# Two attention layers on one core: no mask ring, evenly spaced compares, centring on ScalarE, two groups of signs ahead, another order of the end

### What does this kernel compute?

```python
h = relu(layernorm(x))                         # x: 4096 x 128
H = h @ W_fc + b_fc                            # first layer, one head
scores = where(adj > 0, s_src[:, None] + s_dst[None, :], -1e9)
x = x + softmax(scores, axis=1) @ H            # adj: 4096 x 4096 int32, 64 MB
h = relu(layernorm(x))
h = (h @ W).reshape(4096, 4, 32)               # second layer, four heads
e = leaky_relu(si[:, :, None] + sj.T[None, :, :], 0.2)
attn = softmax(where(adj > 0, e, -9e15), axis=-1)
out = einsum('nhm,mhd->nhd', attn, h).reshape(4096, 128)
x = x + gamma * (out - mean(out)) * rsqrt(var(out) + 1e-5) + beta
```

### What was edited?

The ring and its copies are gone: TensorE reads the mask tile itself. The adjacency is staged in two buffers of a tile each instead of one, and the compares are spread at four to five a row tile in place of loops with two empty steps. ScalarE makes mean - x with the mean as bias, the relu has scale -1, and 1/sd is applied as the scale when the features leave PSUM. The per-head row terms si are stored in two halves, the first after tile 19, so that signs of groups 0, 1 and part of 2 and the mask passes of groups 0 and 1 stand inside the row loop. All row loops are unrolled. At the end seven of the eight x1 blocks are loaded ahead, into buffers of their own, the combination of the last unit is split in a positive and a negative half, and the final sums come after it.

```diff
+        stage_even = one.take(QUARTERS * QCOLS, I32, 4).rearrange("p (q n) -> p q n", q=QUARTERS)
+        stages = [stage_even, stage_odd]
 
...
-        slots = [slot0, slot_of(0), slot_of(two.at), slot_of(two.at + GT * CH)]
...
         two.at += 2 * GT * CH
         sib = [sib0, sib1]
...
-            with sp.Fori(1 + RAW_TILES, T) as t:
+            def load_tile(t):
+                n = t - RAW_TILES
                 for q in range(QUARTERS):
-                    sp.wait_ge(compared, (t - RAW_TILES) * 4 + (q - 3))
-                    sp.dma_start(stage[:, q, :], adj[ds(t, 1), q].rearrange("a p n -> (a p) n")).then_inc(adj_in[q], 16)
+                    if n >= 2:
+                        sp.wait_ge(compared, (n - 2) * QUARTERS + q + 1)
+                    sp.dma_start(stages[n % 2][:, q, :], adj[t, q]).then_inc(adj_in[n % 2][q], 16)
+            for t in range(1 + RAW_TILES, T - 4):
...
+                sp.wait_ge(si_sb, c + 1)
+                sp.dma_start(si_rows[2 * c:2 * c + 2].rearrange("c r i -> r c i"),
+                             siT.rearrange("r (c i) -> r c i", c=2)).then_inc(si_out, 16)
+            store_si(0)
+            load_tile(T - 4)
             sp.wait_ge(si_out, 16)
             load_si(0, 0)
-            sp.wait_ge(si_sb, 2)
-            sp.dma_start(si_rows[3], siT[:, 3 * P:4 * P]).then_inc(si_out, 16)
+            for t in range(T - 3, T):
+                load_tile(t)
+            store_si(1)
             sp.wait_ge(si_out, 32)
             load_si(0, 1)
...
-            for f in range(2):
+            for f in (0, 1, 2, 3, 4, 5, 7):
                 load_x1(f)
             for f in range(T // 4):
                 sp.wait_ge(final, f + 1)
                 sp.dma_start(out[:, 4 * f * D:4 * (f + 1) * D].rearrange("p (t d) -> p t d", t=4), y_of(f)).then_inc(out_done[f % 2], 16)
-                if f + 2 < T // 4 - 2:
-                    sp.wait_ge(out_done[f % 2], 16 * (f // 2 + 1))
-                    load_x1(f + 2)
-                elif f + 2 < T // 4:
-                    sp.wait_ge(x1_in[f % 2], 16 * (f // 2 + 1))
-                    load_x1(f + 2)
+                if f == 1:
+                    sp.wait_ge(out_done[0], 16)
+                    load_x1(6)
...
-            def tile_step(m, s):
...
-                if not (isinstance(m, int) and m == 0):
-                    relu(m - 1, 1 - s)
+            def centre(m, s):
                 act.wait_ge(var1, m + 1)
+                act.activation(hn[:, s], x1[:, s], ACT.Identity, bias=mv[:, 2:3], scale=-1.0).then_inc(hn1, 1)
                 act.activation(mv[:, 6:7], mv[:, 3:4], ACT.Sqrt, bias=eps[:, :]).then_inc(sd1, 1)
-                if not (isinstance(m, int) and m == 0):
-                    store_x1(m - 1, 1 - s)
-                    features(m - 1, 1 - s)
+            def tile_step(m):
+                if m:
+                    relu(m - 1, (m - 1) % 2)
+                centre(m, m % 2)
+                if m:
+                    store_x1(m - 1, (m - 1) % 2)
+                    features(m - 1, (m - 1) % 2)
...
-                act.activation(hT[:, s], psT[s][:, 0:D], ACT.Relu).then_inc(hT1, 1)
+                act.activation(hT[:, s], psT[s][:, 0:D], ACT.Relu, scale=-1.0).then_inc(hT1, 1)
 
             def features(m, s):
 
                 act.wait_ge(feat_ps, m + 1)
...
+                act.wait_ge(scale1, m + 1)
+                r = inverse1[:, s:s + 1]
+                act.activation(si[:, m, :], psF[s][:, D:D + H], ACT.Copy, scale=r)
+                act.activation(sj[:, m, :], psF[s][:, D + H:D + 2 * H], ACT.Copy, scale=r)
+                act.activation(hfeat[:, m, :, 0:HD], psF[s][:, 0:D].rearrange("p (h w) -> p h w", h=H), ACT.Copy, scale=r).then_inc(feat, 1)
+            for m in range(T):
+                tile_step(m)
+                if m == T // 2 + 3:
+                    si_to_sbuf(0)
+                if m == T - 7:
+                    act.wait_ge(sib_in[0], 16)
+                    act.wait_ge(compared, QUARTERS * (T - 1 - RAW_TILES))
+                if T - 7 <= m < T - 1:
+                    sign(0, 0, (m - (T - 7)) // 3, (m - (T - 7)) % 3)
             relu(T - 1, 1)
             features(T - 1, 1)
             store_x1(T - 1, 1)
+            act.wait_ge(rows_done, T)
+            sign(0, 0, 2, 0)
 
             act.wait_ge(arg1, 1)
             act.activation(bd.rearrange("p t k h -> p (t k h)"), bd.rearrange("p t k h -> p (t k h)"), ACT.Exp).then_inc(bd_ready, 1)
...
-            sign(0, 0, 0, 1)
             for b in range(2):
                 v_middle(0, b)
-            sign(0, 0, 0, 2)
-            hooks = v_hooks(0, [(2, v_high, 2), (2, v_high, 3), (4, v_middle, 2), (4, v_middle, 3)])
-            hooks[2].insert(0, lambda: act.wait_ge(si_out, 32))
-            unit(0, 0, hooks, done=((0, 0), (0, 1), (0, 2)))
+            unit(0, 0, v_hooks(0, [(2, v_high, 2), (2, v_high, 3), (4, v_middle, 2), (4, v_middle, 3)]),
+                 done=((0, 0), (0, 1), (0, 2), (1, 0), (1, 1), (1, 2), (2, 0)))
...
-            def rows(t, s, post):
-                pe.wait_ge(in_ring, t + 1)
-                if not (isinstance(t, int) and t < 2):
+            def rows(t, at):
+                s = t % 2
+                if t >= 2:
                     pe.wait_ge(rows_read, t - 1)
-                pe.nop(nofuse=True)
                 for j in range(T):
-                    if isinstance(t, int) and t == 0 and j % 8 == 0:
-                        pe.wait_ge(g_ready, j // 8 + 1)
+                    if j % (T // QUARTERS) == 0:
+                        q = j // (T // QUARTERS)
+                        if 1 <= t <= RAW_TILES:
+                            pe.wait_ge(raw_compared, (t - 1) * QUARTERS + q + 1)
+                        else:
+                            pe.wait_ge(compared, max(t - RAW_TILES, 0) * QUARTERS + q + 1)
+                        if t == 0:
+                            pe.wait_ge(g_ready, q + 1)
                         pe.nop(nofuse=True)
-                    ins = pe.matmul(acc[s][:, 0:G_COLS], ring[:, s, j].bitcast(FP8), G[:, j, :],
+                    ins = pe.matmul(acc[s][:, 0:G_COLS], mask[:, t, j, :].bitcast(FP8), G[:, j, :],
                                     start=(j == 0), stop=(j == T - 1))
...
+                    if j in at:
+                        at[j]()
                         pe.nop(nofuse=True)
                 ins.then_inc(rows_done, 1)
...
+            for t in range(2, T):
+                m = t - 2
+                at = {8: lambda m=m: turn(m, m % 2), 24: lambda m=m: features(m, m % 2)}
+                if t == T // 2 + 4:
+                    at[28] = lambda: turn_si(0)
+                if t == T - 1:
+                    at = {4: lambda m=m: turn(m, m % 2), 14: lambda m=m: features(m, m % 2), 26: lambda m=m: turn(m + 1, (m + 1) % 2)}
+                rows(t, at)
+            features(T - 2, 0)
+            turn(T - 1, 1)
+            features(T - 1, 1)
...
-                if not (isinstance(m, int) and m < 2):
+                if m >= 2:
                     dve.wait_ge(x1_plus, m - 1)
-                dve.scalar_tensor_tensor(x1[:, s], num[:, 0:D], mv[:, 1:2], tile_of(x_all, m), ALU.mult, ALU.add)
...
                 dve.bn_aggr(mv[:, 2:4], stats[:, 0, :]).then_inc(var1, 1)
                 between(3)
                 dve.wait_ge(sd1, m + 1)
-                dve.reciprocal(mv[:, 4:5], mv[:, 6:7])
-                dve.drain()
-                dve.tensor_scalar(hn[:, s], x1[:, s], mv[:, 2:3], mv[:, 4:5], ALU.subtract, ALU.mult).then_inc(hn1, 1)
+                if m >= 2:
+                    dve.wait_ge(feat, m - 1)
+                dve.reciprocal(inverse1[:, s:s + 1], mv[:, 6:7]).then_inc(scale1, 1)
...
+            compares = [piece for t in range(3, T) for piece in (raw_work(t) if t <= RAW_TILES else stage_work(t))]
+            upto = [0] + [min(len(compares), QUARTERS * (m + 1) + max(0, m - 2) // 2) for m in range(T)]
+            for m in range(T):
+                rows_out(m, parts(compares[upto[m]:upto[m + 1]]))
+                if m == T - 6:
+                    dve.wait_ge(feat, 2 * GT)
+                    for g in range(2):
+                        dve.tensor_scalar(nsj_begun[:, g:g + 1], sj[:, g * GT + GT - 1, 0:1], -1.0, None, ALU.mult)
+                    dve.drain()
+                    sign(0, 0, 0)
+                elif m == T - 5:
+                    sign(0, 0, 1)
+                elif m == T - 3:
+                    mask_pass(0, 0, 0)
+            mask_pass(0, 0, 1)
 
             dve.wait_ge(h_ones, T)
             dve.wait_ge(feat, T)
...
+                    if not (begun and g < 2):
+                        mask_pass(h, c, g)
                     for hook in early.get(g, ()):
                         hook()
                     if g + 1 < GROUPS:
-                        sign(h, c, g + 1)
+                        if not (begun and g == 0):
+                            sign(h, c, g + 1)
```

(174 more changed lines are left out.)

56 lines of the change are left out of this document (14 added, 42 removed).

### What did one profiled run look like?

The page is one execution under the profiler, slowest core; times in us unless marked ns, Lnnn a source line. Parts: engine busy times, 40 slices in busy tenths (PEclk is TensorE's granted clock), DMA queues, the critical chain, the costliest instruction groups (busy, mean ns, idle before and its releaser), DMA issues.

```text
span 687.6 us, 22846 instructions
## 1 busy us (share of the span) xinstructions
PE 584.0 (85%) x9440; PEld 499.6 (73%) x9440; DVE 603.2 (88%) x1058; ACT 515.8 (75%) x502; POOL 53.4 (8%) x107
## 2 busy tenths in 40 slices
PE   2769899999998927999988989988999989999900
PEld 2635555655665517998988989988999989999900
DVE  5899878787777657889999999999999999999965
ACT  3564435444443369999999998999999999999514
POOL 0001323122332210000000000000000000000000
PEclk9999999999999957999999999999999999999955
DMA  7983898998999511010020030020020120100032
GB/s 278 389 341 128 321 334 305 342 333 295 346 330 344 153 39 33 4 45 22 3 63 3 3 63 4 3 63 3 3 64 3 26 40 2 33 3 3 3 122 92
DMA packets 44111, 85.69 MB, mean 125 GB/s; under 512 B 3456, under 2 KB 25088, under 8 KB 44032
## 3 DMA queue, kind: packets, MB, share of 16 engines
q1 hardware_dynamic: 38704, 82.13, 35.1%
q10 hardware_dynamic: 5328, 2.36, 1.2%
HBM read 80.22 MB, written 4.26 MB: 123 GB/s over the span
## 4 chain that ended last, share of the span: by engine, by line
DVE 32%; PE 23%; DMA 20%; issue 13%; ACT 8%; DVEq 3%; ACTq 0%; SPq 0%
PE ps L640 20%; DMA arena<-in_adj 15%; ACT arena L400 6%; DVE arena L868 6%; DVE arena L968 5%; DVE mask L696 4%; DVE arena L975 2%; DVE arena L945 1%; DVE arena L929 1%; DMA mask<-in_b_fc 1%; DMA arena<-si_rows 1%; DVE mask L701 1%; PE ps L587 1%; DVE arena L908 1%; DMA out_rows<-late 1%
## 5 line engine op out<-in xcount | busy, mean ns | idle before, releaser
L640 PE MATMUL ps<-arena 128*128 128x99 bf16 x8192 | 372.4, 208 | 27.1 <-DVE arena L968 19.4
L640 PEld LDWEIGHTS ps<-arena 128*128 128x128 fp8e4 x8192 | 368.7, 97 | 30.9 <-issue 30.5
L400 ACT ACTIVATE arena<-arena,sj 128x2048 int8<-128x2048 f32 x192 | 366.5, 1988 | 7.5 <-PE ps L640 5.7
L587 PE MATMUL ps<-arena 128*128 128x388 bf16 x1024 | 178.7, 327 | 5.5 <-DVE arena L790 5.5
L968 DVE SCALAR_TENSOR_TENSOR arena<-arena,mask 128x2048 uint32<-128x2048 uint32 x64 | 146.2, 2284 | 8.3 <-ACT arena L400 8.3
L587 PEld LDWEIGHTS ps<-arena 128*128 128x128 fp8e4 x1024 | 100.0, 98 | 68.6 <-issue 6.3
L696 DVE TENSOR_SCALAR mask<-arena 128x1024 int32 (+1 forms) x108 | 76.9, 714 | 19.3 <-DMA arena<-in_adj 16.6
L868 DVE TENSOR_SCALAR arena<-arena 128x2048 int8<-128x2048 f32 x64 | 81.3, 1270 | 0.1
L975 DVE TENSOR_SCALAR arena<-arena 128x2048 uint32<-128x2048 uint32 x64 | 78.1, 1220 | 0.0
L351 ACT ACTIVATE arena<-mask 128x2048 int16 (+1 forms) x32 | 61.1, 1909 | 10.1 <-PE ps L587 4.0
L415 ACT ACTIVATE mv<-mv,eps 128x1 f32<-128x1 f32 x31 | 9.1, 295 | 75.9 <-DVE mv L818 75.9
(11 more groups left out here) (110 smaller groups left out, 351.7 us busy)
## 6 DMA issues: line engine op xcount, KB each, us to landing
arena<-in_adj SPq DMA_DIRECT2D x108, 512.0 KB, 5.1
mask<-in_adj SPq DMA_DIRECT2D x5, 2048.0 KB, 21.4
arena<-si_rows SPq DMA_DIRECT2D x8, 1024.0 KB, 9.2
hfeat<-in_x SPq DMA_DIRECT2D x4, 512.0 KB, 5.8
x_rows<-arena ACTq DMA_DIRECT2D x32, 64.0 KB, 4.2
late<-x_rows SPq DMA_DIRECT2D x6, 256.0 KB, 2.9
out_rows<-late SPq DMA_DIRECT2D x6, 256.0 KB, 3.2
arena<-x_rows SPq DMA_DIRECT2D x2, 256.0 KB, 3.7
```

The source lines that it names most:

```text
L400: act.activation(slots[g % SLOTS][:, :, j, :].bitcast(I8), sib[c].rearrange("p (t i) -> p t i", t=HT), ACT.Sign, bias=bias).then_inc(signs, 1)
L587: ins = pe.matmul(acc[s][:, 0:G_COLS], ring[:, s, j].bitcast(FP8), G[:, j, :], start=(j == 0), stop=(j == T - 1))
L640: ins = pe.matmul(ps[:, BANKS * k + b, at:at + 3 * HW], slots[g % SLOTS][:, i, j, :].bitcast(FP8), V[:, g * GT + j, k, :], start=(g == 0 a ...
```

### What were the times without the change?

| what | us |
|---|---|
| time, median of 3 runs (lowest, highest) | 691.12 (687.49, 691.31) |
| the profiled execution's own time | 689.46 |
| its span in the trace | 687.6 |
| TensorE busy from 60 to 240 us of the span | 170.5 of 180 |
| idle of VectorE there before its compares, ended by adjacency loads (chain of waits) | 16.6 |
| first-layer matmul (line 587), 32 a tile | 0.165 in runs of 16 |
| compare of a quarter (line 696), one | 0.71 |
| sign on ScalarE (line 400), one | 1.99 |
| sign on VectorE (line 868), one | 1.27 |
| mask pass (line 968), one | 2.28 |
| negative pass (line 975), one | 1.22 |
| TensorE, ScalarE, VectorE busy from 300 to 400 us | 94%, 99%, 98% |

### What did the forecast say?

The prediction took loads and a nearly full TensorE to bound the rows, the sign and mask chain the stretch between layers, and sums waiting for x1 loads the end: 691 - 8 - 9 - 9 = 665 us, range 656 to 677.

### Did it help?

Run time went down by 3.9%.

The changed kernel takes 664.28 us (median of 4 runs, 661.57 to 666.14) against 691.21 us before, a ratio of 0.961 with a 95% interval of 0.957 to 0.966. The profiled execution has a span of 659.7 us against 687.6; it is the fastest of the four, so the spans differ by 27.9 us and the medians by 26.9.

A forecast was written before the change was run, and what follows sets the result against it.

The forecast's parts named there:

- The rows: forecast 8 us: First-layer row tiles: a second stage buffer ends load waits, VectorE 16.6 us, TensorE 9.5; rows end near 232, not 240.
- at 341 GB/s and a full share, 2.10 MB take 5.9 us: Row tiles: load time per tile for tiles 8 to 31, instead of 6.6 us; the last lands near 211 us.
- three or four rows: End of the row tiles: rows of 5.8 us each that follow the landing of the last load near 211 us.
- less the 3 us that the early load of si costs: Row tiles: loading si early costs the load queue 3 us, taken off the gain in the rows.
- Between the layers and the sweeps: forecast 9 us: Last row to second-layer sweeps: signs and mask work leave the chain and more is done early; 9 us gained.
- 5.2 us of signs and 3.5 us of mask work: Between the layers: two ScalarE signs, one VectorE sign and the mask work after them leave the chain before the first sweep.
- TensorE at 94% can make up little beyond its earlier start: Second-layer sweeps: six more ScalarE signs (12 us) and two groups' VectorE work done early bring little more.
- The end: forecast 9 us: After the last sweep: last reduction starts near 653.5 us, not 661.88; last sum ends near 675; 9 us gained.
- the ring copies would give nothing by themselves: Row tiles: removing the ring copies alone gains nothing, as ScalarE is busy less than half there.
- The rival that VectorE would block on loads with 4.5 compares a row: Row tiles: VectorE blocks in program order, 24 rows take 1 us more each, 697 us; slower by over 1%: chance 0.02.
- The total of 665 us: Whole kernel: 691 us less 8, 9 and 9 us; range 656 to 677, chance 0.95 of faster by over 1%.

### Why the total was right, and which steps were not

**What made the kernel faster.** The change took the kernel from 691.2 to 664.3 us. Of the 27.9 us between the two traces 9.9 us lie in the end, 13.1 between the layers and in the sweeps (the TensorE work of the second layer), and 4.9 in the row tiles of the first layer.

The end is shown by itself: put alone on the kernel before, it gave 10.6 us (680.77 us). The signs and mask passes begun inside the rows are worth 8.9 us: taken back behind the rows, they left the kernel at 673.2 us. But they need the load of si (the per-head row terms) among the adjacency loads, and that cost as much: with the signs behind the rows and that load issued after the last adjacency load, the kernel took 664.05 us, the same as the changed one. So together they are no net gain.

The second stage buffer is needed for the gain in the rows: held to four outstanding quarters as before, the changed kernel took 687.7 us, 23.4 us more. This is not what the buffer would give the kernel before, because at the lower rate the changed kernel's rows were 19.6 us slower than those of the kernel before: the early load of si cost some of it there too, and 4.5 compares a row, each behind its own quarter of a tile, made a row 7.0 us long. In the kernel at 664.05 us, without early signs, the gain beside the end lies mostly in the rows: the last tile was read at 229.2 us instead of 239.7, 10.5 us earlier. The first sweep then began 19.1 us behind it instead of 21.3, and the sweeps took 389.0 us instead of 391.5.

How the 10.5 us of the rows divide between the buffer, the order of the compares and the centring on ScalarE is not shown, as no run has one of them alone. The centring is a rival of weight. In the kernel before, 9.2 of TensorE's 9.5 us of idle time from 60 to 240 us stood before the turns of a tile, behind the centring on VectorE, which shares its program order with the compares (groups of instructions: busy us, mean ns, idle us before them and what ended it):

```profile
L598 PE MATMUL ps<-consts,arena 128*128 128x128 f32 x30 | 9.1, 304 | 9.3 <-DVE arena L823 9.2
```

Moving it to ScalarE is not enough: with the centring on ScalarE and four quarters outstanding, TensorE waited 13.2 us before the turns from 60 to 180 us, against 7.2 in the kernel before, as VectorE was still late with the statistics that the centring needs. Whether the buffer and the order would have been enough without it stays open.

**The rows: forecast 8 us, measured 4.9. The path was wrong, and two terms were mis-sized.** I expected the second buffer to end VectorE's and TensorE's waits for loads. TensorE's ended, but for one hole: from 60 to 180 us it was busy 119.98 us of 120, and a row took it 5.62 us where 31 rows had taken 186.6 us before, 6.02 each. VectorE's did not: it still waited 16.8 us for loads.

The step "at 341 GB/s and a full share, 2.10 MB take 5.9 us" a tile failed, and with it the path that it stood for. I added up the loads and put three or four rows behind the last, as if the loads set the pace. 5.9 us a tile is 355 GB/s, which is what the run with four outstanding quarters had (354 to 358). With eight the loads ran at 410 GB/s, 5.1 us a tile, faster than TensorE uses one. TensorE then set the pace: with the load of si out of the way its 31 rows took 174.5 us, 5.63 each, and the last load was issued at 192.3 us and landed near 202 by the usual 9.6 us (my estimate), nearly five rows ahead of the last. VectorE's reads lagged behind in between, as 4.5 quarters a row arrive in 5.8 us, but that cost TensorE only 1.7 us. I had taken the rate of the old queue for the limit of the path, though its DMA share of 0.96 was reached with four quarters that each waited for a compare. My sum had 228 us without the price of si (211 us and three rows of 5.8), and 229.2 us was measured: that they agree is luck, by another path. The "three or four rows" left 6 us open besides; 232 us comes out with three of them and the 3 us of si added.

The Trainium skill, "DMA: Bandwidth & Descriptors", section "Where 436 GB/s comes from", puts the port ceiling at 435 GB/s; 410 lies below it, so the trace agrees. The same section gives some 358 GB/s, a stack's 716 halved between two cores, as the side that binds for loads from HBM. Here one core ran and went beyond it, so for a core by itself the measurement decides.

The other failed term is "less the 3 us that the early load of si costs". That load copies 8 KB to all 128 partitions, 1 MB in all. I priced it by its bytes at the rate of the others. It takes 9.2 us from issue to landing (median of eight), and the trace of the kernel before had that already, where it ran with hardly any other load beside it (start:end in us, length, busy of TensorE, its weight loads, VectorE, ScalarE and GpSimd, granted clock, DMA share, GB/s):

```profile
232.00:234.00 2.00, 2.00 (x14) 1.34 (x13) 0.52 (x3) 0.70 (x4) 1.08 (x3) 1.00 0.44 125
234.00:236.00 2.00, 2.00 (x15) 1.24 (x13) 1.70 (x7) 0.28 (x1) 0.00 (x0) 1.00 0.68 128
236.00:238.00 2.00, 2.00 (x14) 1.18 (x13) 0.85 (x4) 0.29 (x1) 0.00 (x0) 1.00 1.00 157
```

In the last of these windows the DMA engines are fully busy at 157 GB/s. In the changed kernel the load stands in SyncE's queue ahead of twelve adjacency quarters:

```profile
179.61 0.38 SPq L262 DMA_DIRECT2D arena<-si_rows  x1
180.03 17.38 SPq L249 DMA_DIRECT2D arena<-in_adj  x12
```

VectorE waits 6.4 us, TensorE loses 6.7 us, and the 16 matmuls behind the hole take 4.49 us instead of 2.80, as the granted clock was at 0.50, its lower level of 1.2 GHz, when they began. Moved behind all adjacency loads, in a kernel without early signs, it gave 9.2 us back, three times the forecast's price. The Trainium skill, "DMA: Bandwidth & Descriptors", section "Queues, rings and completion order", says that the descriptors of one sequencer's queue are consumed in ring order on each DMA engine. The trace agrees: the quarter that VectorE waited for until 192.45 us is the first one issued behind the load of si, at 180.03 us.

That SyncE's wait for the store of si was to blame was my first reading of the trace, since no adjacency load was issued from 175.3 to 180.0 us. With the wait two tiles later the kernel took 663.2 us and TensorE paused 6.2 us behind the load of si again, so that is refuted.

**Between the layers and the sweeps: forecast 9 us, measured 7.8 + 5.3 = 13.1.** That signs leave the chain and give an earlier first sweep was right in kind: 21.3 us became 13.6. But I counted 5.2 us of signs and 3.5 us of mask work out of the chain, and the early work gave 5.5 us: without it the first sweep began 19.1 us behind the last row. One thing that I overlooked is that the second group's mask pass stands behind the last row, in the chain between the layers, where it takes 1.94 us. The other 2.2 us came without early work; their cause was not looked for.

The step that failed is "TensorE at 94% can make up little beyond its earlier start". ScalarE entered the sweeps with seven signs of 1.99 us in hand and VectorE with two groups masked; TensorE swept without a pause from 248.35 us until 293.5, and the sweeps took 5.3 us less. Without the early work TensorE paused four times in the first 50 us of the sweeps, and they took 388.9 us against 386.2. So 2.7 of the 5.3 us are that lead. The other 2.6 us stay open.

**The price of that lead.** Taking the early work out costs 8.9 us (673.2 us); the early load of si that it needs costs 9.2 us. One pays for the other. The forecast had both signs right and so small a price for si that it missed this.

**The end: forecast 9 us, measured 9.9 in the trace and 10.6 alone.** Right in its steps: the last reduction had waited for sums that waited for x1 loads (it started 9.4 us behind the last matmul), and now starts 0.8 us behind it. The combination took 2.5 us (forecast 2.4), statistics and scales 6.0 (6.8), the sums 11.3 (10.6). By its own terms the forecast comes to 10 us and not 9, as the last sum had ended at 685.1 us and 675 was forecast.

**What gave nothing.** That the ring copies would give nothing by themselves held: with the ring back for 16 of 32 tiles the kernel took 663.0 us. The rival that VectorE would block on loads with 4.5 compares a row cost TensorE next to nothing at 410 GB/s (1.7 us), but at 356 GB/s it came about: then 31 rows took 205.3 us, 6.6 each, and the kernel 687.7 us.

The total of 665 us came out right because the rows were forecast 3.1 us too well, the stretch between the layers and the sweeps 4.1 us too badly, and the end 0.9. That is luck: the misses have different causes and happen to cancel, and inside the rows a rate taken too low and the wrong engine taken for the pace did so once more.

### What carries over to other kernels?

A rate seen with few transfers outstanding (here 341 GB/s with four quarters, 410 with eight) need not be the ceiling: give the queue a second tile of buffers before the bytes are held to be the limit, and then ask again which engine sets the pace. A load's price is its own time in the trace, not its bytes at another load's rate, above all for one that copies a small source to all partitions, and what stands behind it in the same queue pays for it. Work moved into an earlier stage must be charged with the inputs that it drags along.

### What did the runs show of the hardware that was not expected?

Loads of 512 KB ran at 410 GB/s with up to eight outstanding and at 354 to 358 GB/s with up to four. The copy of 8 KB to 128 partitions ran at 125 to 157 GB/s with the DMA engines up to fully busy; whether its common source or its form makes it so was not tried. After a pause of TensorE of 6.7 us the granted clock was at 0.50, and 16 matmuls took 0.28 us each where 0.175 is usual.
